# Engines that meet by semaphores alone, and one-hot comparisons whose index row lies in PSUM

**Profiler page.** How to read it: one execution, slowest core, us unless ns; L and a number is a source line. 1 busy time by engine, 2 the same in 40 slices (tenths; PEclk the granted TensorE clock), 3 DMA queues, 4 the chain that set the end, 5 groups by cost and what they waited for, 6 DMA issues and landing times. The chain is left out here.

```text
span 4792.4 us, 79506 instructions
## 1 busy us (share of the span) xinstructions
PE 2976.6 (62%) x16421; PEld 2271.6 (47%) x16421; DVE 3245.0 (68%) x8135; ACT 1621.4 (34%) x4109; POOL 3399.7 (71%) x3443
## 2 busy tenths in 40 slices
PE   3355555555355555555748888888846666666666
PEld 2255555455333333333548888877734333333333
DVE  8666666666455555555847777777656888888885
ACT  7411111111144444444413333333222444444442
POOL 6677777777677777776557777777643777777773
PEclk9999999999965555555569999999955899888996
DMA  2133333333266766665158787788532666666662
GB/s 56 41 77 75 76 76 76 75 76 76 68 196 208 211 206 210 207 209 182 38 203 291 275 284 278 274 280 278 203 79 65 182 180 183 184 183 184 183 180 69
DMA packets 666451, 775.94 MB, mean 162 GB/s; under 512 B 259392, under 2 KB 529587, under 8 KB 666388
## 3 DMA queue, kind: packets, MB, share of 16 engines
q1 hardware_dynamic: 404340, 454.83, 31.0%
q0 software_dynamic: 111360, 133.32, 12.1%
q10 hardware_dynamic: 150688, 187.09, 10.9%
HBM read 428.34 MB, written 346.54 MB: 162 GB/s over the span
## 5 line engine op out<-in xcount | busy, mean ns | idle before, releaser
L652 POOL DMA_INDIRECT rec_s<-r_rec,r_place_i x808 | 819.7, 1015 | 247.5 <-issue 227.7
L2052 POOL DMA_INDIRECT e_bg<-b_tab,e_idx x808 | 768.2, 951 | 257.8 <-issue 218.8
L1840 POOL DMA_INDIRECT e_feats<-n_tab,e_idx x808 | 762.3, 943 | 246.3 <-issue 237.4
L1583 POOL DMA_INDIRECT e_x<-in_x,e_idx x707 | 727.1, 1028 | 237.6 <-issue 213.0
L614 PE MATMUL r_got<-r_seen,r_hot_t 128*128 128x25 f32 x1616 | 379.7, 388 | 445.8 <-issue 302.5
L614 PEld LDWEIGHTS r_got<-r_seen,r_hot_t 128*128 128x128 f32 x1616 | 359.9, 328 | 461.9 <-issue 306.7
L556 DVE SCALAR_TENSOR_TENSOR r_junk<-r_row,key,consts 128x128 bf16<-128x128 int32 x808 | 237.6, 349 | 339.1 <-DMA r_row<-in_src_flat 339.1
L1903 PE MATMUL e_qp<-e_qg,e_same 128*128 128x194 f32 x1616 | 306.3, 344 | 134.1 <-DVE e_prod L1980 92.7
L2092 PE MATMUL e_z<-e_h,e_w 128*128 128x512 f32 x404 | 258.0, 725 | 196.2 <-ACT e_h L2112 196.2
L1637 PE MATMUL e_z<-e_attr,e_we 32*128 32x512 f32 x202 | 205.9, 1121 | 273.6 <-DMA e_x<-in_x,e_idx 175.8
L1913 PE MATMUL e_sump<-e_weighted,e_same 128*128 128x194 f32 x1616 | 367.9, 386 | 2.6 <-ACT e_rows L1952 0.2
(11 more groups left out here) (371 smaller groups left out, 7084.1 us busy)
## 6 DMA issues: line engine op xcount, KB each, us to landing
run<-e_rows ACTq DMA_DIRECT2D x404, 256.0 KB
run<-e_rows ACTq DMA_DIRECT2D x101, 784.0 KB
q_rows<-e_zero SPq DMA_DIRECT2D x101, 776.0 KB
e_qg<-q_rows SPq DMA_DIRECT2D x101, 776.0 KB
r_row<-in_src_flat SPq DMA_DIRECT2D x202, 256.0 KB
a_rows<-e_zero SPq DMA_DIRECT2D x101, 512.0 KB
e_ag<-a_rows SPq DMA_DIRECT2D x202, 256.0 KB, 3.8
e_dst<-dst_keys SPq DMA_DIRECT2D x101, 256.0 KB
```

Of the source, the lines that this page charges most:

```text
L652: pool.indirect_dma_start(rec_s, bass.IndirectOffsetOnAxis(place_i[:, ch.s, t:t + 1], 0), rec[:, ch.s, t, :], None).then_inc(sent[ch.s], 16)
L1583: pool.indirect_dma_start(sent_x[:, un.s, q, h, :], None, a["x"], bass.IndirectOffsetOnAxis(idx[:, un.s, h, q:q + 1], 0)).then_inc(got[un. ...
L1840: pool.indirect_dma_start(feats[:, un.s, t, 0:D], None, n_tab, bass.IndirectOffsetOnAxis(idx[:, un.at(four), t:t + 1], 0)).then_inc(got[un ...
L2052: pool.indirect_dma_start(b_g[:, ch.s, t, :], None, b_tab, bass.IndirectOffsetOnAxis(idx[:, ch.s, t:t + 1], 0)).then_inc(got[ch.s], 16)
```

**Starting point.**

- time, median of 3 (lowest to highest): 4800.73 us (4799.09 to 4808.56)
- profiled execution, own time / span: 4794.16 us / 4792.4 us
- GpSimd busy: 3399.7 us (71%), 3443 instructions
- VectorE busy: 3245.0 us (68%)
- TensorE busy / weight loads: 2976.6 us (62%) / 2271.6 us (47%)
- ScalarE busy: 1621.4 us (34%)
- VectorE at L556 in the sort: busy, idle before: 237.6 us, 339.1 us (for the row of sources from DRAM)

**Task.**

```python
def _L0_gnn_ref(nodes, edges, globals_, senders, receivers, We_kernel, We_bias, epsilon, W1, b1, W2, b2):
    sent = jnp.take(nodes, senders, axis=0)
    edge_feat = mish(sent + edges @ We_kernel + We_bias)
    aggr = jax.ops.segment_sum(edge_feat, receivers, num_segments=num_nodes)
    nodes = (1.0 + epsilon) * nodes + aggr
    ...
# _L1_gnn_ref: segment sum, max and mean of the edge attributes by source, then an MLP
# _L2_gnn_ref: attention with a segment softmax by destination, then an MLP
# _L3_gnn_ref: an MLP per edge, summed by source, then an MLP per node
    x = _layernorm(x + _L0_gnn_ref(x, edge_attr_16, ..., src, dst, ...), axis=-1)
    x = _layernorm(x + _L1_gnn_ref(x, edge_index, edge_attr_32, ...), axis=-1)
    x = _layernorm(x + _L2_gnn_ref(x, edge_index, edge_attr_32, ...), axis=-1)
    x = _layernorm(x + _L3_gnn_ref(x, src, dst, edge_weight1, ...), axis=-1)
```

**Patch.** The barriers between stages get `sem_only=True` and all 14 blocks get `no_gpsimd_drain=True`. The index row is also written as float32 into a PSUM bank, `iota_p`, and the one-hot comparisons of the histogram and of the sort become `tensor_tensor` with this row as their first input instead of `scalar_tensor_tensor` with `iota_b`. Waits, shapes, outputs and the order of the instructions stay.

```diff
         def end_stage():
 
-            nc.all_engine_barrier()
+            nc.all_engine_barrier(sem_only=True)
             nc.clear_and_free_semaphores(taken_sems)
             taken_sems.clear()
-            nc.all_engine_barrier()
+            nc.all_engine_barrier(sem_only=True)
...
+        iota_p = sort.enter_context(nc.psum_tensor("iota_p", [P, 512], F32))[:, 0:P]
...
-            with nc.Block() as block:
+            with nc.Block(no_gpsimd_drain=True) as block:
...
                     dve.tensor_copy(iota_b[:, :], iota)
+                    dve.tensor_copy(iota_p, iota)
...
-                                dve.scalar_tensor_tensor(hot_lane[:, un.s * 2 + j, 0:TPC - 1], bcast_mid(iota_b[:, :], TPC - 1), 0.0,
+                                dve.tensor_tensor(hot_lane[:, un.s * 2 + j, 0:TPC - 1], bcast_mid(iota_p, TPC - 1),
                                                   bcast_last(lane[0][:, bass.ds(at, TPC - 1)], P),
-                                                  ALU.add, ALU.is_equal).then_inc(lanes, 1)
+                                                  ALU.is_equal).then_inc(lanes, 1)
...
-                            dve.scalar_tensor_tensor(hot_lane[:, ch.s], bcast_mid(iota_b[:, :], TPC), 0.0,
-                                              bcast_last(lane[0][:, cols], P), ALU.add, ALU.is_equal).then_inc(hot_made, 1)
-                            dve.scalar_tensor_tensor(hot_blk[:, ch.s], bcast_mid(iota_b[:, 0:BLOCKS], TPC), 0.0,
-                                              bcast_last(blk[0][:, cols], BLOCKS), ALU.add, ALU.is_equal).then_inc(hot_made, 1)
+                            dve.tensor_tensor(hot_lane[:, ch.s], bcast_mid(iota_p, TPC),
+                                              bcast_last(lane[0][:, cols], P), ALU.is_equal).then_inc(hot_made, 1)
+                            dve.tensor_tensor(hot_blk[:, ch.s], bcast_mid(iota_p[:, 0:BLOCKS], TPC),
+                                              bcast_last(blk[0][:, cols], BLOCKS), ALU.is_equal).then_inc(hot_made, 1)
...
-                            dve.scalar_tensor_tensor(dlane[:, ch.s], bcast_mid(iota_b[:, :], TPC), 0.0,
-                                              bcast_last(lane[1][:, cols], P), ALU.add, ALU.is_equal).then_inc(dhot_made, 1)
+                            dve.tensor_tensor(dlane[:, ch.s], bcast_mid(iota_p, TPC),
+                                              bcast_last(lane[1][:, cols], P), ALU.is_equal).then_inc(dhot_made, 1)
...
```

More of the change, by code:

```diff
@@ L364, in hots @@
                                 at = (un.n * 2 + j) * TPC
-                                dve.scalar_tensor_tensor(hot_lane[:, un.s * 2 + j, 0:TPC - 1], bcast_mid(iota_b[:, :], TPC - 1), 0.0,
+                                dve.tensor_tensor(hot_lane[:, un.s * 2 + j, 0:TPC - 1], bcast_mid(iota_p, TPC - 1),
                                                   bcast_last(lane[0][:, bass.ds(at, TPC - 1)], P),
-                                                  ALU.add, ALU.is_equal).then_inc(lanes, 1)
-                                dve.scalar_tensor_tensor(hot_blk[:, un.s * 2 + j], bcast_mid(iota_b[:, 0:BLOCKS], TPC), 0.0,
+                                                  ALU.is_equal).then_inc(lanes, 1)
+                                dve.tensor_tensor(hot_blk[:, un.s * 2 + j], bcast_mid(iota_p[:, 0:BLOCKS], TPC),
                                                   bcast_last(blk[0][:, bass.ds(at, TPC)], BLOCKS),
-                                                  ALU.add, ALU.is_equal).then_inc(blks, 1)
+                                                  ALU.is_equal).then_inc(blks, 1)
                         pipeline(dve, [(index, 0), (hots, 1)], UNITS, RING)
@@ L563, in dst_hots @@
                             wait(dve, dadded, ch.n + 1 - RING)
-                            dve.scalar_tensor_tensor(dlane[:, ch.s], bcast_mid(iota_b[:, :], TPC), 0.0,
-                                              bcast_last(lane[1][:, cols], P), ALU.add, ALU.is_equal).then_inc(dhot_made, 1)
-                            dve.scalar_tensor_tensor(dblk[:, ch.s], bcast_mid(iota_b[:, 0:BLOCKS], TPC), 0.0,
-                                              bcast_last(blk[1][:, cols], BLOCKS), ALU.add, ALU.is_equal).then_inc(dhot_made, 1)
+                            dve.tensor_tensor(dlane[:, ch.s], bcast_mid(iota_p, TPC),
+                                              bcast_last(lane[1][:, cols], P), ALU.is_equal).then_inc(dhot_made, 1)
+                            dve.tensor_tensor(dblk[:, ch.s], bcast_mid(iota_p[:, 0:BLOCKS], TPC),
+                                              bcast_last(blk[1][:, cols], BLOCKS), ALU.is_equal).then_inc(dhot_made, 1)
                         def follow(ch):
```

**Predicted.** GpSimd was taken to set the pace where the change acts. Scatters 48 us and marks 2 us less, waits up to 8 us more, meetings 6 us less: together 48 us less, 4753 us, range 4738 to 4785 us.

**After the run.** The edit saved 1.3% of the run time.

The kernel takes 4742.11 us (median; 4741.52 to 4746.59), against 4804.65 us for the kernel before, timed beside it on the same chips (4799.09 to 4816.95). The ratio is 0.9868, with a 95% interval of 0.9847 to 0.989: 1.3% less. The profiled spans are 4739.4 and 4792.4 us, 53.0 us apart: the profiled execution of the kernel before took 4794.16 us, some 10 us less than the median of the kernel before, so the traces show less of a gain than the timed runs (63 us by the ratio).

What follows compares the result with a forecast made beforehand.

Steps and rivals of the forecast that it cites:

- The main cause: Sort: long VectorE instructions with all inputs in SBUF stretch GpSimd's scatters; the index row in PSUM ends that.
- The term of the sort: Sort: 808 scatters fall from 1015 to about 955 ns, 48 us, plus 2 us for 25 marks; waits may grow 8 us.
- the wait for the place: Sort: GpSimd's waits of 17.7 us for the place VectorE computes may grow by 8 us.
- the rival: Sort and histogram: stretch stays, comparisons slow down, 120 us more, 6 us less for meetings, 4915 us; slower given 0.04.
- The feared cost of a float32 input from PSUM: Histogram: each of 404 successive VectorE comparisons becomes 0.3 us slower, 120 us more.
- The term of the meetings: Block ends and barriers: already cheap; some 30 meetings at 0.2 us saved give 6 us.

**Why the prediction came out right, and where two of its terms did not.**

**The main cause held.** The kernel became faster mainly because GpSimd's scatters in the sort are no longer stretched by VectorE's wide comparisons once the index row lies in PSUM. The prediction said that GpSimd sets the pace of the sort, that a long VectorE instruction with all inputs in SBUF stretches GpSimd's indirect DMA beside it, and that the index row in PSUM would end this. With the row moved alone, and every meeting of the engines as before, the kernel took 0.9898 of the time before (0.9881 to 0.9915): by the ratio some 49 us less, of 63 us for the whole change. The mean scatter fell from 1015 to 964 ns there. In the kernel before, the 187 scatters that begin during a 128x512 comparison take 1184 ns in the mean, and those that begin beside other work or none take 957 ns; in the kernel after both take 960 ns. Operation and memory were told apart both ways: `tensor_tensor` from SBUF kept scatters of 1023 ns, `scalar_tensor_tensor` from PSUM had 965 ns. With only the destination comparisons (two of the four in each chunk of the sort) reading the row from SBUF again, the mean was 998 ns. That the row became float32 with the move was not tried by itself, but in the first edge stage float32 instructions with both inputs in SBUF stretch gathers to as much as 1460 ns.

The Trainium skill's page "SBUF — State Buffer", section "SBUF: two separate sides", says that VectorE and GpSimd share a pair of SBUF ports which a VectorE instruction with two SBUF inputs holds against a GpSimd instruction that reads SBUF, for its whole length. By that rule one input in PSUM frees the pair, and the traces agree: no scatter was longer than 1089 ns then, against 1487 ns.

**The term of the sort was about right.** The prediction put the shorter scatters at 48 us, with 2 us more for the 25 small DMAs that set marks ahead of them and up to 8 us given back in waits: 42 us net. The traces of the kernels before and after show 33.7 us (32.2 from the first to the last scatter, 1.4 from the first mark to the first scatter). The busy time of the 808 scatters fell by 38.8 us (819.7 to 780.9), for the mean stopped at 966 ns instead of the 955 ns assumed. Scatters with nothing beside them take 960 ns in that trace, and the 174 that begin during one of the mask comparisons, four per chunk, which still read two inputs from SBUF, take 989 ns, which adds 5.0 us in sum. What had been feared did not come: the wait for the place stayed at 17.8 us (17.7 before). Of the 6.6 us between 38.8 and 32.2 us, 6.2 us are idle time put down to issue. How much of the shortfall is real stays open, as the traces differ among themselves. With the row in SBUF the sort took 1065.9 us in the kernel before, and 1069.4, 1072.5 and 1073.4 us in the three runs that left the row there; with the row alone in PSUM it took 1028.6 us. By the timed runs the row alone is worth 49 us, and with 6 or 7 us of the histogram taken off some 42 us are left for sort and marks, as forecast.

**The histogram was left out of the sum.** It appeared in the rival only, as a place to lose 120 us. It became 6.2 us shorter. There too gathers had been stretched, one to 5.07 us, and VectorE had to wait for their buffers, 3.9 us before and 0.9 us after; that is half of the gain, and what made the other half was not isolated. It does come with the row: with the row alone moved the histogram took 132.4 us, with `tensor_tensor` from SBUF 139.3 us. The feared cost of a float32 input from PSUM did not come: the 128x384 comparison takes 546 ns before and after.

**The term of the meetings failed in its reasoning.** A meeting is the end of a block or a barrier, where the engines wait for each other. The term was 6 us, some 30 meetings at 0.2 us, taken from a seam where VectorE is idle 2.02 us. That seam follows a block in which GpSimd had issued nothing, and it stayed at 2.07 us. The cost sits elsewhere and is lumped: at the first meeting that drains GpSimd after it has issued DMAs. Behind the histogram 6.95 us became 0.52 us, behind the sort 8.29 us became 1.67 us, and ahead of the second edge stage 5.9 us went. The seam change as a whole is worth 0.35% (ratio 0.9965, 0.9951 to 0.9978, with the row left in SBUF), about 17 us, near three times the term.

**And its halves do not add.** Blocks undrained with full barriers behind the stages made the kernel 0.2% slower (ratio 1.0022, 1.0009 to 1.0035); barriers by semaphores with drained blocks did nothing (1.0006, 0.9995 to 1.0017). The drain is paid at the first meeting that asks for it. At a block's end it can run beside the last work of the other engines, and behind the second edge stage the traces fit that; at the barrier it cannot, and the gap there grew from 4.76 to 13.22 us. Only with both asked for nowhere does it vanish. The prediction treated all meetings as alike and equally cheap.

So the time, 4753 us forecast and 4742 us measured, is right for its main cause, and its two misses both made the gain larger than forecast: some 6 us from the histogram and some 11 us more than forecast from the seams. By the ratio the gain was 63 us and not 48 us, still inside the range, which reached down to 4738 us. That it stayed inside was in part luck, as nothing in the prediction covered these two.

In the traces the stages behind the sort are slightly longer after than before (2.4 us in the first edge stage and 3.9 us from the second to the end; gathers 947 instead of 944 ns in the median). The run with the old comparison on PSUM and with the seams undrained has 945 to 947 ns as well, the one with `tensor_tensor` on SBUF and the same seams 944 ns, and the one with the row alone moved 944 ns; so neither the seams nor the row explain it by themselves, and it stays open.

**What to carry to other kernels.**

Where GpSimd paces a stage with indirect DMAs, compare their mean with their minimum: a gap between them beside long two-input VectorE instructions means that one constant operand may be worth moving to PSUM, even where the instruction itself gets no faster. Price a drain at a seam where GpSimd has just issued DMAs, not at a quiet one, and take it out of blocks and barriers together or not at all, as a put-off drain can lose the work it was hidden behind. The gathers of the first edge stage still average 1031 ns against a minimum of 941, beside instructions that read SBUF twice: the longest, up to 1932 ns, begin during the scan of 1289 ns at L1755. Moving one operand there was not tried.

**What the runs showed of the hardware.**

- The stretch has no fixed size: a gather of 0.94 us took 5.07 us when VectorE ran its comparisons back to back, and ended 0.82 us after the last of them. Scans of 1.27 us that read a PSUM tile left the gathers beside them at 951 to 955 ns in the mean.
- It went one way only. In the kernel before, the 404 comparisons of 128x512 took 0.76 us at most, also beside scatters that had begun first.
- Short instructions with two SBUF inputs stretch little: beside the mask comparisons of 349 ns, four in a row, scatters took 980 to 989 ns in the mean and 1089 ns at most.
- `tensor_tensor` and `scalar_tensor_tensor` took the same time on 128x512 elements, with the row as bf16 in SBUF (690 and 689 ns) or as float32 in PSUM (684 and 682 ns).
- A meeting that drains GpSimd soon after it has issued DMAs cost 6.4 us (behind the histogram) and 6.6 us (behind the sort) more than one by semaphores. Behind the second edge stage it cost 8.4 us with the drain in the barrier alone (13.22 against 4.85 us in the kernel after) and nothing with the drain at the block's end (4.76 us). After a block without any DMAs of GpSimd it cost nothing (2.02 and 2.07 us).
